# The q/k bias of a fused transformer block: copied into the PSUM bank by ScalarE instead of added by a bias matmul

## The diff under test

In windows 0 to 11 the matmul that adds the bias of q and k (`ones2` times `qk_rows`, line 1058) is gone. In its place ScalarE copies the bias, which now lies broadcast over all 128 partitions in `qk_b`, into the PSUM bank, and the products start with `start=False` and add onto it. The bias tile is loaded once for each batch by a DMA of 256 KB. The projections of the start-up keep their bias matmuls. The copies stand in ScalarE's order at f = 5 (tiles 0 and 1) and f = 6 (tiles 2 and 3).

```diff
+            def load_qk_b(b):
+                sp.dma_start(qk_b[:, :], bias_rows[b, 0:1, :].broadcast_to([P, QK])).then_inc(qk_b_in, 16)
...
                 if left >= 3:
-                    sp.wait_ge(qk_rows_in, 16 * b + 32)
-                    sp.wait_ge(qk_mm, TPG * (G + AHEAD))
-                    load_qk_rows(b + 3)
+                    sp.wait_ge(seed_s, TPG * (G + 2))
+                    load_qk_b(b + 3)
...
+            def bias_seed(J, H, t, b):
+                if t < 2:
+                    act.wait_ge(h2_lo_s, 2 * J + 2)
+                else:
+                    act.wait_ge(kpos_s, TPG * H + t - 1)
+                if t == 0:
+                    act.wait_ge(qk_b_in, 16 * (b - LEAD) + 16)
+                act.activation(Q[t % 2][:, :], qk_b[:, :], ACT.Copy).then_inc(seed_s, 1)
...
                     if f == 7 and do_a:
                         negative_part(H, 2)
                     turns(c, G, g, f)
+                    if f == 5 and do_a:
+                        bias_seed(J, H, 0, b + LEAD)
+                    if f == 6 and do_a:
+                        bias_seed(J, H, 2, b + LEAD)
...
                         act_high(c - 2, (f - 2) % FC, first and f < 4)
...
                     if f == 5 and do_a:
+                        bias_seed(J, H, 1, b + LEAD)
+                    if f == 5 and do_a:
                         negative_part(H, 0)
...
                     sine(c, g, f)
+                    if f == 6 and do_a:
+                        bias_seed(J, H, 3, b + LEAD)
...
             def project(H, t, b, h=hT):
                 sl = slice(t * P, (t + 1) * P)
+                seeded = not (isinstance(H, int) and H < AHEAD)
+                if seeded:
+                    pe.wait_ge(seed_s, TPG * (H - AHEAD) + t + 1)
                 for k in range(DC):
-                    passes(Q[t % 2][:, :], (h[0][:, k, sl], h[1][:, k, sl]),
-                           (wqkv_hi[:, k, 0:QK], wqkv_lo[:, k, 0:QK]), k == 0, False)
+                    last = passes(Q[t % 2][:, :], (h[0][:, k, sl], h[1][:, k, sl]),
+                                  (wqkv_hi[:, k, 0:QK], wqkv_lo[:, k, 0:QK]), k == 0 and not seeded,
+                                  k == DC - 1 and seeded, seeded)
...
-                else:
-                    last = pe.matmul(Q[t % 2][:, :], ones2[:, :], qk_rows[:, b % 2, :], start=False, stop=True)
+                elif not seeded:
+                    last = pe.matmul(Q[t % 2][:, :], ones2[:, :], qk_rows[:, :], start=False, stop=True)
...
                     for t in range(TPG):
-                        last = pe.transpose(banks[ch][:, t * P:(t + 1) * P], xn_b[:, t, ch * P:(ch + 1) * P],
-                                            ident[:, :])
+                        last = pe.matmul(banks[ch][:, t * P:(t + 1) * P], xn_b[:, t, ch * P:(ch + 1) * P],
+                                         ident[:, :], start=t == 0, stop=t == TPG - 1, is_transpose=True)
                     last.then_inc(tr_h, 1)
...
                     if f == 6 and do_a:
-                        qk_bank_free(H, 0)
                         pe.wait_ge(v_s, 2 * H + 1)
                         project(H, 2, bh)
...
                     if f == 5 and do_a:
-                        pe.wait_ge(qk_rows_in, 16 * (b + LEAD))
-                        pe.wait_ge(h2_lo_s, 2 * J + 2)
                         pe.wait_ge(x1_s, 2 * J + 2)
                         project(H, 0, bh)
...
                     if f == 7 and do_a:
-                        qk_bank_free(H, 1)
                         project(H, 3, bh)
```

More of the change, by code:

```diff
@@ L60, in adaln_block @@
     split_rows = nc.dram_tensor("split_rows", (BATCH, 2, QK + 2 * D), F32, kind="Internal").ap()
+    bias_rows = nc.dram_tensor("bias_rows", (BATCH, 1, QK), F32, kind="Internal").ap()
     full_rows = nc.dram_tensor("full_rows", (BATCH, 3, D), F32, kind="Internal").ap()
@@ L91, in adaln_block @@
         expo = sb("expo", [P, TPG])
-        qk_rows = sb("qk_rows", [P, 2, QK], F32R)
+        qk_rows = sb("qk_rows", [P, QK], F32R)
+        qk_b = sb("qk_b", [P, QK])
         o_rows = sb("o_rows", [P, 2 * D], F32R)
@@ L156, in adaln_block @@
         c8, th_rows = nt[0:BATCH, 1, 0:D], nt[0:4 * FC, 1, D:D + P]
-        b2h = qk_rows[0:2, 1, :]
+        b2h = o_rows[0:2, :]
         stage_qkv = stage[:, 0:DC * QKV].rearrange("p (k n) -> p k n", k=DC)
@@ L180, in adaln_block @@
         x_in, x_out0, x_out1 = sem("x_in"), sem("x_out0"), sem("x_out1")
-        qk_rows_in, o_rows_in, prep_rows_in, gb_in = (
-            sem(n) for n in ("qk_rows_in", "o_rows_in", "prep_rows_in", "gb_in"))
+        qk_rows_in, qk_b_in, o_rows_in, prep_rows_in, gb_in = (
+            sem(n) for n in ("qk_rows_in", "qk_b_in", "o_rows_in", "prep_rows_in", "gb_in"))
         cura_s, stat_a, aggr_a, ve_a_s, rs_a_s, xn_a_s = (
             sem(n) for n in ("cura_s", "stat_a", "aggr_a", "ve_a_s", "rs_a_s", "xn_a_s"))
+        seed_s = sem("seed_s")
         tr_a, hT_hi_s, hT_lo_s = sem("tr_a"), sem("hT_hi_s"), sem("hT_lo_s")
@@ L265, in _, with load_qk_rows @@
             sp.wait_ge(rows_s, 2)
+            sp.dma_start(bias_rows.rearrange("b o n -> b (o n)"), qk8).then_inc(rows_out, 16)
             sp.dma_start(split_rows[:, 0, 0:QK], sp_hi[:, 0:QK].bitcast(F32)).then_inc(rows_out, 16)
             sp.dma_start(split_rows[:, 1, 0:QK], sp_lo[:, 0:QK].bitcast(F32)).then_inc(rows_out, 16)
-            def load_qk_rows(b):
-                sp.dma_start(qk_rows[0:2, b % 2, :].bitcast(F32), split_rows[b, :, 0:QK]).then_inc(qk_rows_in, 16)
+            def load_qk_rows():
+                sp.dma_start(qk_rows[0:2, :].bitcast(F32), split_rows[1, :, 0:QK]).then_inc(qk_rows_in, 16)
+            def load_qk_b(b):
+                sp.dma_start(qk_b[:, :], bias_rows[b, 0:1, :].broadcast_to([P, QK])).then_inc(qk_b_in, 16)
             def load_o_rows(b):
@@ L294, in _ @@
             sp.wait_ge(zeros_s, ZEROS)
-            sp.wait_ge(rows_out, 80)
-            load_qk_rows(1)
+            sp.wait_ge(rows_out, 96)
+            load_qk_rows()
+            load_qk_b(LEAD)
             load_prep_rows(0)
@@ L306, in _ @@
                 sp.dma_start(xr[:, b, :, :], x_v[b]).then_inc(x_in, 16)
-            sp.wait_ge(qk_rows_in, 16)
-            load_qk_rows(2)
             sp.wait_ge(mg_s, 1)
@@ L368, in _ @@
             assert made[0] == CONSTS
-            for rows in (ones2[:, :], b2_rows[:, :], qk_rows[:, :, :], o_rows[:, :]):
+            for rows in (ones2[:, :], b2_rows[:, :], qk_rows[:, :], o_rows[:, :]):
                 gp.memset(rows.bitcast(F32), 0.0).then_inc(zeros_s, 1)
@@ L1025, in _, with passes @@
         def _(pe):
[L1026 to L1030, removed]
+            def passes(out, a, b, first, last, seeded=False):
+                pe.matmul(out, a[0], b[0], start=first, stop=False, skip_group_check=seeded)
+                pe.matmul(out, a[0], b[1], start=False, stop=False, skip_group_check=seeded)
+                return pe.matmul(out, a[1], b[0], start=False, stop=last, skip_group_check=seeded)
             def transpose_a(H, banks=Q):
@@ L1048, in project @@
                 sl = slice(t * P, (t + 1) * P)
+                seeded = not (isinstance(H, int) and H < AHEAD)
+                if seeded:
+                    pe.wait_ge(seed_s, TPG * (H - AHEAD) + t + 1)
                 for k in range(DC):
-                    passes(Q[t % 2][:, :], (h[0][:, k, sl], h[1][:, k, sl]),
-                           (wqkv_hi[:, k, 0:QK], wqkv_lo[:, k, 0:QK]), k == 0, False)
-                if isinstance(b, int) and b == 0:
+                    last = passes(Q[t % 2][:, :], (h[0][:, k, sl], h[1][:, k, sl]),
+                                  (wqkv_hi[:, k, 0:QK], wqkv_lo[:, k, 0:QK]), k == 0 and not seeded,
+                                  k == DC - 1 and seeded, seeded)
+                if isinstance(H, int) and H < GPB:
                     pe.wait_ge(rows_s, 2)
```

## What the kernel has to compute

```python
h = layernorm(x) * (1 + ca) + sa                       # ca, sa: one row for each batch
q = feature_map(h @ Wq + bq)                           # feature_map(x) = elu(x) + 1
k = feature_map(h @ Wk + bk)
v = h @ Wv + bv
kv = einsum('bhnd,bhne->bhde', k, v)
out = einsum('bhnd,bhde->bhne', q, kv) / (einsum('bhnd,bhd->bhn', q, k.sum(axis=2)) + EPS)
x = x + ga * (out @ Wo + bo)
h = layernorm(x) * (1 + cb) + sb
hidden = h @ W1 + b1
act = relu(hidden + 0.1 * (cos(th) * w_re + sin(th) * w_im) * w_im * sin(th + 0.1 * hidden))
x = x + gb * (act @ W2 + b2)
```

## Baseline

| what | value |
|---|---|
| median of 3 runs | 759.34 us (757.49 to 759.91) |
| the profiled execution's own time | 761.09 us |
| its span | 759.3 us |
| PE (TensorE matmul) busy | 710.8 us, 94% |
| DVE (VectorE) busy | 597.3 us, 79% |
| ACT (ScalarE) busy | 431.9 us, 57% |
| POOL (GpSimd) busy | 362.8 us, 48% |
| chain that ended last | PE 60%, DVE 23%, issue 8%, ACT 4%, POOL 3% |

### Its profile

How to read it: one execution, slowest core, us unless ns; L and a number is a source line. 1 busy time by engine, 2 the same in 40 slices (tenths; PEclk the granted TensorE clock), 3 DMA queues, 4 the chain that set the end, 5 groups by cost and what they waited for, 6 DMA issues and landing times.

```text
span 759.3 us, 12866 instructions
## 1 busy us (share of the span) xinstructions
PE 710.8 (94%) x4267; PEld 622.8 (82%) x4267; DVE 597.3 (79%) x1232; ACT 431.9 (57%) x682; POOL 362.8 (48%) x455
## 2 busy tenths in 40 slices
PE   6998859999999999999999999999999999899995
PEld 4576748888888889798888889798888988788885
DVE  3864686879798887878797887878798867988974
ACT  1423427575745757476645758476655757556563
POOL 3043424346454555546454555537364555546342
PEclk9979878999999999999999999999999999999999
DMA  5250000000011000200011000200010000000001
GB/s 197 115 190 0 15 0 2 1 15 30 1 42 64 1 28 7 83 14 28 0 35 69 0 28 7 83 14 28 1 36 14 3 28 8 28 2 28 35 1 55
DMA packets 9913, 25.33 MB, mean 33 GB/s; under 512 B 1026, under 2 KB 6222, under 8 KB 8852
## 3 DMA queue, kind: packets, MB, share of 16 engines
q1 hardware_dynamic: 9740, 24.81, 9.0%
q10 hardware_dynamic: 136, 0.05, 0.0%
HBM read 16.38 MB, written 8.48 MB: 33 GB/s over the span
## 4 chain that ended last, share of the span: by engine, by line
PE 60%; DVE 23%; issue 8%; ACT 4%; POOL 3%; DMA 1%; DVEq 1%; SPq 0%; POOLq 0%; ACTq 0%
PE U L1028 5%; PE U L1030 5%; PE U L1029 5%; PE Y L1028 5%; PE Y L1029 5%; PE Y L1030 5%; PE Q L1028 4%; PE Q L1029 4%; PE Q L1030 3%; DVE xn_b L852 3%; DVE a_lo L878 2%; DVE wk L866 2%; DVE wk L872 2%; PE V L1028 2%; PE Q L1105 2%
## 5 line engine op out<-in xcount | busy, mean ns | idle before, releaser
L417 POOL TENSOR_SCALAR wk<-wk,cur_f 128x512 f32<-128x512 f32 x128 | 96.2, 752 | 115.3 <-DVE wk L872 115.3
L1028 PE MATMUL Y<-w_hi,a_hi 128*128 128x256 f32 x512 | 149.0, 291 | 2.3 <-DVE a_lo L878 2.3
L1029 PE MATMUL Y<-w_lo,a_hi 128*128 128x256 f32 x512 | 144.5, 282 | 0.0
L1030 PE MATMUL Y<-w_hi,a_lo 128*128 128x256 f32 x512 | 144.4, 282 | 0.0
L552 ACT ACTIVATE nt<-U,cur_f 128x512 int32<-128x512 f32 x128 | 88.0, 687 | 95.2 <-PE U L1030 93.5
L878 DVE SCALAR_TENSOR_TENSOR a_lo<-wk,a_hi 128x512 fp32r<-128x512 f32 x128 | 107.5, 839 | 30.4 <-ACT a_hi L566 30.4
L872 DVE SCALAR_TENSOR_TENSOR wk<-wk,gcoef,U 128x512 f32<-128x512 f32 x128 | 93.6, 732 | 27.3 <-ACT wk L558 26.9
L1028 PE MATMUL U<-h_hi,w_hi 128*128 128x512 f32 x256 | 108.9, 425 | 4.7 <-DVE wk L872 2.5
L558 ACT ACTIVATE wk<-wk,cur_f 128x512 f32<-128x512 f32 x128 | 92.4, 722 | 30.4 <-DVE wk L866 30.2
L866 DVE SCALAR_TENSOR_TENSOR wk<-U,nt 128x512 f32<-128x512 f32 x128 | 87.9, 686 | 23.3 <-ACT nt L552 22.0
L392 POOL TENSOR_TENSOR kf<-kf,er 128x512 f32<-128x512 f32 x32 | 44.7, 1402 | 122.3 <-ACT er L512 121.9
(11 more groups left out here) (188 smaller groups left out, 1541.1 us busy)
## 6 DMA issues: line engine op xcount, KB each, us to landing
xr<-in_L_attn_x SPq DMA_DIRECT2D x8, 1024.0 KB, 4.9
out<-xr SPq DMA_DIRECT2D x16, 512.0 KB, 2.6
stage<-in_L_ffn_W SPq DMA_DIRECT2D x2, 1024.0 KB, 5.4
q_ring<-in_L_wmod SPq DMA_DIRECT2D x1, 1536.0 KB, 6.4
ga_b<-full_rows SPq DMA_DIRECT2D x8, 128.0 KB, 2.8
bv_b<-full_rows SPq DMA_DIRECT2D x8, 128.0 KB, 3.0
gb_b<-full_rows SPq DMA_DIRECT2D x8, 128.0 KB, 2.9
stage<-in_L_attn_Wq SPq DMA_DIRECT2D x1, 256.0 KB, 9.2
```

Of the source, the lines that this page charges most:

```text
L417: gp.tensor_scalar(wk[:, f % 4, :], wk[:, f % 4, :], 1.0, cur_f[:, g, FC + f:FC + f + 1], ALU.mult, ALU.add).then_inc(tb_s, 1)
L1028: pe.matmul(out, a[0], b[0], start=first, stop=False)
L1029: pe.matmul(out, a[0], b[1], start=False, stop=False)
L1030: return pe.matmul(out, a[1], b[0], start=False, stop=last)
```

## On the chip

New time over old: 1.0029, so close to no change.

| | before | after |
|---|---|---|
| median | 759.07 us (20 runs) | 761.78 us (20 runs, 758.56 to 765.28) |
| ratio | | 1.0029, 95% interval 1.0017 to 1.0041 |
| profiled execution: its own time, its span | 761.09 us, 759.3 us | 759.34 us, 757.6 us |
| PE busy | 710.8 us | 699.4 us |
| ACT busy | 431.9 us | 455.1 us |

The changed kernel is slower by 0.29%, 2.7 us. TensorE has 11.4 us less to do, and none of it comes back. Here g is 0 in the first window of a batch and 1 in the second; a pair is these two windows, timed from the transposes of q (`Q<-ident,qp`) to those two windows later.

A forecast was written before the change was run, and what follows sets the result against it. TensorE was taken to set the pace in the windows. Bias matmuls removed, 11.4 us, less 5.7 us lost to tile 0's copies, gave a net gain of 5.7 us: 753.6 us, range 748.0 to 759.0 us.

The forecast's parts named there:

- should follow when TensorE comes sooner: Ahead of the second transposes: VectorE, nearly as tight, hangs on TensorE's earlier steps; TensorE's waits there at most 0.2 us.
- stands still mostly where the shared Q banks are not free: In the windows: TensorE sets the pace, busy for 94% of the span, idle mostly for the shared Q banks.
- if nothing else moved: In 12 windows: removing four bias matmuls each saves about 0.95 us a window, 11.4 us in all.
- the copy of tile 0 costs 0.3 us (g = 1) and 0.65 us (g = 0): Ahead of tile 0's projection: the copy waits for `h_lo` and delays the projection, six times each, 5.7 us in all.
- The price by which it was sized: On ScalarE: each 128x512 copy takes about 0.65 us, a little less than the 0.69 us of activation `nt`.
- the copies of tiles 1 to 3 fall into time in which ScalarE waits: On ScalarE: these copies have their banks early and fall into its waits for TensorE; no loss counted.
- The strongest way to the other side: Every window: two copies, 1.3 us, on the path against 0.95 us gained; 763.5 us; slower by over 0.3%: chance 0.07.

## Afterwards

### Why the prediction was wrong

**The main cause.** The forecast was a gain of 5.7 us, 11.4 us of matmuls removed less 5.7 us of waiting for one copy; the measured outcome is a loss of 2.7 us. The change takes 48 matmuls of 0.235 us from TensorE, 11.3 us in twelve windows, 1.9 us for each pair of windows (g = 0 and g = 1, the two windows of a batch); a pair took 86.0 us before and 86.1 us after. Three things take the gain, each shown by a run of its own: a second path with no slack, over VectorE and GpSimd, keeps 0.6 of the 1.9 us; TensorE's wait for the copy of tile 0 takes 0.9 us; and the copy of tile 2, which delays that second path, takes 0.5 us.

| for each pair of windows | us | shown by |
|---|---|---|
| bias matmuls left out, nothing in their place | 86.0 to 84.7: -1.3 (of 1.9) | a run of that kernel, median 7.5 us less than before |
| TensorE waits for the copy of tile 0 | +0.67 (g = 0) and +0.25 (g = 1) | the trace; with tile 0's matmul put back 85.5 us a pair, median 5.4 us less than before |
| the copy of tile 2 ahead of `a_hi` on ScalarE | +0.5 | moved behind `er` of tile 1: 85.6 us a pair, median 2.1 us less than before |
| sum | +0.1 | 86.1 |

The last two rows are what separates the kernel with nothing in place of the matmuls (84.7 us a pair) from the changed kernel (86.1 us). So the windows alone leave the time about where it was. Over the twelve windows, from second transposes to second transposes, the profiled execution of the changed kernel took 520.1 us against 519.4 before, and 1.3 to 1.4 us of that are the cost of one stretch at half clock (the first and the last pair, unlike those between, gained 0.3 and 0.7 us).

The 2.7 us of the medians come, as far as can be told, from that clock; this part is argued and not shown. The wait for the copy of tile 0 lengthens the idle time of TensorE in windows with g = 0 from 1.01 and 0.48 us to 1.01 and 1.15 us, and behind such a pair of gaps the granted clock can fall to its lower level for 3.4 us. It did so at one of the five such places in the profiled execution, at three of five where the bias matmuls were kept beside the copies, and at none of five with the copy of tile 2 moved; with the shorter gaps (the kernel before, the three with matmuls left out, the one with tile 0's matmul put back) at none of 25. The mean clock of the single runs agrees: of the 32 runs of the three kernels that have tile 0's copy, 15 lie at 0.973 or below, and of the 49 runs with a clock on record of the other five kernels none does. In the changed kernel time goes with it: its six runs at 0.979 have a median of 759.5 us, its six at 0.968 to 0.971 one of 763.2 us. The mean clock also holds the start-up, where every trace has stretches at half clock, and only profiled executions show where it fell, so how many falls a median run has in its windows was not seen.

**Point by point.**

- That nothing but TensorE and the Q banks holds the windows, and that VectorE "should follow when TensorE comes sooner": this is the step that failed. It is true of the second transposes, whose longest wait for `hT_lo` stayed at 0.2 us. It is false at the transposes of q. The chain that ends on them begins at the positive part of tile 1, so it is sooner only by the matmuls of tiles 0 and 1; those of tiles 2 and 3 run beside it. With g = 1 it had no slack before: GpSimd's scaling of q ended at 456.48, and TensorE's transposes started at 456.54. With only the matmuls of tiles 0 and 1 left out a window with g = 1 took 40.94 us, with only those of tiles 2 and 3 left out 41.24 us, and 41.35 us before: 0.41 against 0.11 us for the same number of matmuls (medians 5.7 and 3.5 us below before). With g = 0 the path had 0.8 us of slack; there they gave 0.45 and 0.46 us.
- That TensorE "stands still mostly where the shared Q banks are not free": in the twelve windows that isn't so. Before, between 140 and 625 us, its matmuls waited 5.0 us for `kvm` on VectorE, 2.4 us ahead of tile 0's projection and 1.7 us for `hT_lo`. Nothing in the sum hung on it.
- That removing the four matmuls of each window would give 11.4 us "if nothing else moved": by itself it gives 7.5 us by the medians (95% interval 5.9 to 11.3 us) and 8 us by the pairs. This term was 3.4 to 3.9 us too large.
- That the copy of tile 0 costs 0.3 us (g = 1) and 0.65 us (g = 0): right, 0.25 and 0.67 us. The price by which it was sized, about 0.65 us for a copy, was 0.58 to 0.60 us in the rows. The Trainium skill says in "ScalarE: Activation LUTs", section "What ACT_TABLE_LOAD costs", that an activation with immediate scale and bias takes 186 ns and 0.833 ns for each element of a row. For 512 elements that is an estimate of 613 ns, a little above what the rows show.
- That the copies of tiles 1 to 3 fall into time in which ScalarE waits: right for tiles 1 and 3 as far as the traces show, wrong for tile 2. ScalarE does have idle time there, but in program order the copy stood ahead of `a_hi`, on which the VectorE chain hung. It cost 0.5 us a pair, 3 us in all, about half as much as the wait for tile 0 (5.5 us). The forecast had put this term at nothing.
- The strongest way to the other side was that the copies delay ScalarE's own chain and two of four land on the path of every window. It gave 763.5 us, and the measured time is 761.78 us. The kind of loss is right for tile 2; that the number is near is luck. It set a cost of 1.3 us for each window against a gain of 0.95 us, and measured were 0.7 us (84.7 to 86.1 us for a pair) against 0.65 us.
- The clock was not in the forecast at all: the gap was priced at its length. Each of the four falls behind such a gap cost 1.3 to 1.6 us more, with the reservation above on how much the gap had to do with it.

### What to carry to other kernels

An engine that is busy for 98% of the time (TensorE before, 499.1 of 510 us in the windows) can still have a rival path with no slack, and no wait need show it. Before the time of a removed instruction is counted as gained, look for each operand that the engine takes up right after its producer ended, and count in full only the work that stands ahead of that producer's chain. Work moved to a half-idle engine with a fixed order of instructions can delay what stands behind it in that order; here the same copy two places later was worth 0.5 us in 86. And look at what frees the place that the moved work writes: here the bank of tile 0 came free last, so its copy stood between the bank's last reader and the waiting matmul. With a bias matmul for that tile (rows of one fixed batch) and copies for the other three the kernel took 5.4 us less than before.

### What the runs showed of the hardware

Two short gaps seem to be able to touch the clock. TensorE idled 1.01 us and, after 0.9 us of small matmuls, 1.15 us, and at four of the fifteen such places in three traces (the changed kernel, the one with bias matmuls beside the copies, the one with the copy of tile 2 later) the granted clock fell to its lower level, 1.2 GHz, within half a microsecond of the start of the next projection, and stayed there for 3.4 us while TensorE had work. In the other five traces the second gap was 0.4 to 0.5 us, and at none of the 25 places did it fall. If the length of the gap made no difference, all four falls would lie among the fifteen by chance in some 1.5% of cases, an estimate from these counts; three of the four come from one execution, so it is less firm than that. The Trainium skill, in "TensorE: Matmul & The Clock Gate", section "A second HAM failure mode: psum-queue depth-cycling", says of another kernel that short idle times between its groups of matmuls came often enough to make the clock go down and up; these traces agree, with the gaps above. I found nothing in the traces that tells at which of the gaps it falls. It fits with this that the 20 runs of the changed kernel spread over 6.7 us (758.56 to 765.28), the longer ones at the lower mean clock.
